# The last two halves of a streamed cross attention: order of units, attended values, sums, division and weight loads

**Profile.** The page is one execution under the profiler, slowest core; times in us unless marked ns, Lnnn a source line. Parts: engine busy times, 40 slices in busy tenths (PEclk is TensorE's granted clock), DMA queues, the critical chain, the costliest instruction groups (busy, mean ns, idle before and its releaser), DMA issues.

```text
span 2414.7 us, 48019 instructions
## 1 busy us (share of the span) xinstructions
PE 2360.6 (98%) x16490; PEld 1854.1 (77%) x16490; DVE 1708.7 (71%) x3489; ACT 1917.9 (79%) x4928; POOL 505.0 (21%) x592
## 2 busy tenths in 40 slices
PE   7999999999999999999999999999999999999886
PEld 5787787777777778778778778778778777777664
DVE  5777777777777777777777777777677777766346
ACT  3888888888888888888888888888888888888324
POOL 2131131131131131121221221221221221220000
PEclk8999999999999999999999999999999999999988
DMA  6444444444444444444443443444444444443600
GB/s 178 131 105 106 130 107 106 129 105 107 128 110 105 124 112 104 124 114 102 124 116 100 125 118 99 125 116 103 123 115 104 124 112 107 119 103 93 241 5 10
DMA packets 180778, 272.07 MB, mean 113 GB/s; under 512 B 61062, under 2 KB 94342, under 8 KB 173110
## 3 DMA queue, kind: packets, MB, share of 16 engines
q1 hardware_dynamic: 175638, 264.53, 41.4%
q10 hardware_dynamic: 4896, 4.46, 0.6%
HBM read 104.83 MB, written 9.05 MB: 47 GB/s over the span
## 4 chain that ended last, share of the span: by engine, by line
PE 92%; issue 5%; DVE 1%; ACT 1%; POOL 1%; DMA 0%; SPq 0%; POOLq 0%; DVEq 0%; ACTq 0%
PE ps_proj L1149 21%; PE ps_proj L1117 21%; PE ps_unit L1209 15%; PE ps_out L1234 14%; PE ps_tile L1187 10%; PE ps_out L1187 5%; PE ps_unit L1287 1%; PE ps_out L1287 1%; PE ps_tile L1128 0%; PE ps_proj L1287 0%; PE ps_unit L1338 0%; ACT probs L667 0%; PE ps_proj L1370 0%; PE ps_proj L1255 0%; PE ps_tile L1287 0%
## 5 line engine op out<-in xcount | busy, mean ns | idle before, releaser
L667 ACT ACTIVATE probs<-ps_unit 128x512 f32<-128x512 f32 x1552 | 935.3, 604 | 343.5 <-PE ps_unit L1209 343.4
L874 DVE TENSOR_REDUCE block_neg_max<-ps_tile 128x1 f32<-128x512 f32 x1046 | 720.7, 689 | 346.1 <-PE ps_tile L1187 319.7
L676 ACT ACTIVATE ps_tile<-ps_tile,block_neg_max 128x512 f32<-128x512 f32 x1046 | 700.2, 669 | 12.4 <-DVE block_neg_max L874 12.4
L1209 PEld LDWEIGHTS ps_unit<-q_stack,k_stack 98*128 98x128 f32 x3104 | 588.9, 190 | 133.0 <-ACT probs L667 4.3
L1209 PE MATMUL ps_unit<-q_stack,k_stack 98*128 98x256 f32 x3104 | 627.6, 284 | 1.4 <-ACT probs L667 1.3
L604 POOL TENSOR_TENSOR o_acc<-o_acc,alpha_cols 128x256 f32<-128x256 f32 x196 | 140.6, 738 | 1710.6 <-DMA alpha_cols<-rows 1701.4
L874 DVE TENSOR_REDUCE block_neg_max<-ps_out 128x1 f32<-128x512 f32 x522 | 359.9, 690 | 167.6 <-PE ps_out L1187 154.4
L1187 PE MATMUL ps_tile<-k_stack,q_stack 96*128 96x512 f32 x1046 | 424.0, 406 | 6.7 <-DMA k_stack<-k_lo 4.5
L1234 PE MATMUL ps_out<-probs,v_sb 128*32 128x256 f32 x6272 | 360.4, 382 | 1.6 <-ACT probs L667 1.6
L676 ACT ACTIVATE ps_out<-ps_out,block_neg_max 128x512 f32<-128x512 f32 x522 | 349.2, 669 | 2.3 <-DVE block_neg_max L874 2.3
L1234 PEld LDWEIGHTS ps_out<-probs,v_sb 128*32 128x32 f32 x6272 | 194.9, 110 | 154.1 <-issue 36.9
(11 more groups left out here) (184 smaller groups left out, 2205.9 us busy)
## 6 DMA issues: line engine op xcount, KB each, us to landing
k_stack<-k_hi SPq DMA_DIRECT2D x784, 128.0 KB, 2.4
ctx_raw<-in_ctx SPq DMA_DIRECT2D x49, 1024.0 KB, 5.4
k_stack<-k_lo SPq DMA_DIRECT2D x392, 128.0 KB, 2.4
alpha_cols<-rows SPq DMA_DIRECT2D x196, 128.0 KB
weight_raw<-in_w_gate_up SPq DMA_DIRECT2D x22, 256.0 KB, 4.7
turned_stats<-stats_t SPq DMA_DIRECT2D x98, 48.0 KB, 4.7
q_stack<-turned_stats SPq DMA_DIRECT2D x196, 8.0 KB, 2.0
integer_weights<-weight_int ACTq DMA_DIRECT2D x22, 128.0 KB, 1.9
```

What stands on the lines that cost most here:

```text
L667: nc.scalar.activation(probs[:, unit % SLOTS, :], unit_bank(h, s), ACT.Exp).then_inc(unit_exped, 1)
L676: nc.scalar.activation(tile_banks[tile % 3], tile_banks[tile % 3], ACT.Exp, bias=block_neg_max[:, eta, tile_column(s):tile_column(s) + 1], ...
L874: nc.vector.tensor_reduce(block_neg_max[:, (r - 1) % 2, tile_column(s):tile_column(s) + 1], tile_banks[tile % 3], AX.X, ALU.max, negate=Tr ...
L1209: last = nc.tensor.matmul(unit_bank(h, s)[:, T * j:T * (j + 1)], k_stack[(h - 3) % KEPT][0:ROWS + 2, head, P * kt:P * (kt + 1)], q_stack[0 ...
```

**Old kernel.**

| what | value |
|---|---|
| time, median of 3 runs (lowest to highest) | 2416.53 us (2414.88 to 2416.89) |
| profiled execution: its time, its span | 2416.53 us, 2414.7 us |
| PE busy | 2360.6 us, 98% |
| ACT busy | 1917.9 us, 79% |
| DVE busy | 1708.7 us, 71% |
| POOL busy | 505.0 us, 21% |
| chain that ended last, PE's share | 92% |

**Computes.**

```python
ln1 = layernorm(x)                                   # x: (256, 512)
q, k, v = ln1 @ w_q.T, ctx @ w_k.T, ctx @ w_v.T       # ctx: (25088, 512); 16 heads of 32
x = x + softmax(q k^T * 32**-0.5) v @ w_o.T           # per head, over all 25088 keys

ln2 = layernorm(x)
q_lat, k_lat, v_lat = ln2 @ Wq_down, ln2 @ Wk_down, ln2 @ Wv_down    # 16 heads of 64
q, k = [lat @ up_c, rope(lat @ up_e)]; v = v_lat @ Wv_up
x = x + softmax(causal(q k^T / sqrt(32))) v @ Wc

xq = fake_quant(layernorm(x))                         # 8 bits, one scale for all
h = fake_quant(silu(xq @ wq(w_gate).T) * (xq @ wq(w_up).T))          # 1408 wide; wq: 8 bits by row
x = x + h @ wq(w_down).T
```

**Change tried.** For the last two halves the order of the units changes from head pair, chunk, key tile to chunk, key tile, head pair, so that both head pairs of one chunk and key tile (a group) come one behind the other. The outputs of the last two halves are done two groups at a time among the units, the output of the half before them in two pieces, each half into a bank of ps_out of its own; for the last half, the second chunk has a bank of its own. The last sum and the division are done by chunk, and the first chunk's projection stands ahead of the last two groups. The softmax sums' inverses get a buffer of their own. The loads of w_o and Wq_down go ahead of the last scores, that of Wc goes behind the projection, and that of the up weights behind Wk_down's. Of the eight groups of gate transposes, four stay among the units and four move behind the projection, where ScalarE copies them.

```diff
-        wo_sb = over("wo_sb", [P, C, D])
-        down_at = spot[0]
+
+        down_at = wk_at
         v_down_at = probs_at + 6 * C * I
         down_sb = [over("down_sb0", [P, C, H * L]), over("down_sb1", [P, C, H * L]),
                    over("down_sb2", [P, C, H * L], at=v_down_at)]
-        gate_t = over("gate_t", [P, C, I], BF16)
-        wc_sb = over("wc_sb", [P, C, D])
+        block = 4 * C * BK
+        assert spot[0] == wk_at + 16 * C * D and ctx_at == spot[0] + 2 * block and NB % 2 == 1
+        wo_sb = over("wo_sb", [P, C, D], at=spot[0] + block)
+        wc_sb = over("wc_sb", [P, C, D], at=spot[0] + block)
+        gate_t = over("gate_t", [P, C, I], BF16, at=ctx_at)
+        inverse_cols = over("inverse_cols", [P, C, T], at=ctx_at + 2 * C * I)
+        assert 2 * C * I + 4 * C * T <= 2 * block
...
         TURNS = len(turn_groups())
-        GATE_TURNS = sum(group[0][0] is gate_q for group in turn_groups())
-        EARLY_TURNS = 3 * GATE_TURNS // 2
-
-        def gate_turn(h, s):
-
-            n = STEPS * (h - HALVES - 1) + s - STEPS // 2 if isinstance(h, int) else -1
-            return n // 3 if n >= 0 and n % 3 == 0 and n // 3 < GATE_TURNS else None
+
+        GATE_TURNS = sum(group[0][0] is gate_q for group in turn_groups()) // 2
+        EARLY_TURNS = 3 * GATE_TURNS
+
+        def turn_bank(n):
+            return (ps_proj if GATE_TURNS <= n < EARLY_TURNS else ps_tile)[:, n % 2, :].bitcast(BF16)
         def turn_source(n):
-            return turn_banks[n % 2][:, 0:P * len(turn_groups()[n])]
+            return turn_bank(n)[:, 0:P * len(turn_groups()[n])]
...
+        def late(n):
+
+            return n >= HALVES - 2
+
+        def unit_place(n, s):
+            return (s % 2, s // 8, s % 8 // 2) if late(n) else (*pair_of(s), s % KT)
+
         def unit_slot(n, jp, a, kt):
-            return (STEPS * n + 8 * jp + 4 * a + kt) % SLOTS
+            return (STEPS * n + (8 * a + 2 * kt + jp if late(n) else 8 * jp + 4 * a + kt)) % SLOTS
+
+        def out_bank(n, a):
+
+            return 1 if n == HALVES - 2 or n == HALVES - 1 and a == 1 else 0
...
+                if h == HALVES:
+                    sync.wait_ge(v_projected, 2 * (HALVES - 2))
+                    sync.dma_start(wo_sb[:], wo).then_inc(wo_landed, 16)
+                    sync.wait_ge(k_projected, 2 * HALVES)
+                    sync.dma_start(down_sb[0][:], wq_down).then_inc(attn_landed, 16)
...
+            sync.wait_ge(inverse_stored, 16 * 4)
             sync.wait_ge(v_projected, 2 * HALVES)
-            sync.dma_start(wo_sb[:], wo).then_inc(wo_landed, 16)
-            sync.wait_ge(inverse_stored, 16 * 4)
-            sync.wait_ge(out_scaled, 2 * HALVES)
             for chunk in range(C):
-                spread_row(inverse_dram, chunk, inverse_landed)
-            sync.wait_ge(unit_scored, STEPS * HALVES)
-            load_integers(1, up_q)
+                spread_row(inverse_cols, inverse_dram, chunk, inverse_landed)
...
             sync.wait_ge(blocks_zeroed, 1)
-            sync.dma_start(down_sb[0][:], wq_down).then_inc(attn_landed, 16)
...
-            for dst, w in ((down_sb[1], wk_down), (cos_sb, cos), (sin_sb, sin), (mask_sb, mask), (wc_sb, wc)):
+            for dst, w in ((cos_sb, cos), (sin_sb, sin), (mask_sb, mask), (down_sb[1], wk_down)):
                 sync.dma_start(dst[:], w).then_inc(attn_landed, 16)
+            sync.wait_ge(unit_scored, STEPS * HALVES)
+            load_integers(1, up_q)
             sync.wait_ge(pair_used, 8 * HALVES)
...
+            sync.wait_ge(attended_projected, QT)
+            sync.dma_start(wc_sb[:], wc).then_inc(wc_landed, 16)
...
-                                        ps_out[:, 0, :], ALU.add).then_inc(out_added, 2)
+                                        ps_out[:, out_bank(half_done, 0), :], ALU.add).then_inc(out_added, 2)
+
+            def divide(chunks, added):
+
+                dve.wait_ge(inverse_landed, 16 * C)
+                dve.wait_ge(out_added, added)
+                nc.vector.tensor_tensor(o_acc[:, chunks, :], o_acc[:, chunks, :], inverse_cols[:, chunks, :], ALU.mult
+                                        ).then_inc(out_divided, 1)
...
-                    n = gate_turn(h, s - 1)
-                    if n is not None:
-                        dve.wait_ge(gate_turned, n + 1)
-                        nc.vector.tensor_copy(turn_target(n), turn_source(n)).then_inc(gate_t_made, 1)
...
-            add_out(HALVES - 1)
-
-            dve.wait_ge(inverse_landed, 16 * C)
-            dve.wait_ge(out_added, 2 * HALVES)
-            nc.vector.tensor_tensor(o_acc[:], o_acc[:], alpha_cols[:], ALU.mult).then_inc(out_divided, 1)
-
-            def residual(projected):
+
+            def move_gate(first, last):
+
+                for n in range(first, last):
+                    dve.wait_ge(gate_turned, n + 1)
+                    nc.vector.tensor_copy(turn_target(n), turn_source(n)).then_inc(gate_t_made, 1)
+
+            add_out(HALVES - 2)
+            move_gate(0, GATE_TURNS // 2)
+            divide(slice(0, 2), 2 * (HALVES - 1))
+            move_gate(GATE_TURNS // 2, GATE_TURNS)
+            dve.wait_ge(out_scaled, 2 * HALVES)
+            for a in range(2):
+                chunk = 2 + a
+                dve.wait_ge(pair_used, 8 * (HALVES - 1) + KT * (a + 1))
+                nc.vector.tensor_tensor(o_acc[:, chunk, :], o_acc[:, chunk, :],
+                                        ps_out[:, out_bank(HALVES - 1, a), T * a:T * (a + 1)], ALU.add
+                                        ).then_inc(out_added, 1)
+                divide(slice(chunk, chunk + 1), 2 * (HALVES - 1) + a + 1)
...
+            def score_unit(h, s):
+
+                n = h - 3
+                jp, a, kt = unit_place(n, s)
+                for j in range(2):
+                    head = HG * a + 2 * jp + j
+                    last = nc.tensor.matmul(unit_bank(h, s)[:, T * j:T * (j + 1)],
+                                            k_stack[n % KEPT][0:ROWS + 2, head, P * kt:P * (kt + 1)],
+                                            q_stack[0:ROWS + 2, HP * (n % 2) + head, :], start=True, stop=True)
+                last.then_inc(unit_scored, 1)
...
-                    if s == (1 if h <= HALVES else 3) and in_range(h, 4, LAST):
-                        output(h - 4)
-
-            def output(half_done):
-
-                need(pe, out_added, 2 * half_done)
-                pe.wait_ge(v_made, KT * (half_done // 2 + 1))
-                pe.wait_ge(unit_exped, STEPS * (half_done + 1))
-                for a in range(2):
-                    for kt in range(KT):
-                        for j in range(HG):
-                            head = HP * (half_done % 2) + HG * a + j
-                            last = nc.tensor.matmul(ps_out[DH * j:DH * (j + 1), 0, T * a:T * (a + 1)],
-                                                    v_sb[half_done // 2 % 2][:, kt, DH * head:DH * (head + 1)],
-                                                    probs[:, unit_slot(half_done, j // 2, a, kt),
-                                                          T * (j % 2):T * (j % 2 + 1)],
-                                                    start=(kt == 0), stop=(kt == KT - 1))
-                        last.then_inc(pair_used, 1)
-
-            halves(pe, half)
-            output(HALVES - 1)
+                    if s == 1 and in_range(h, 4, HALVES):
+                        output(h - 4, 0, 2 * KT)
+
+            def output(n, first, end):
+
+                need(pe, out_added, 2 * (n if out_bank(n, first // KT) == 0 and not late(n) else 0))
+                pe.wait_ge(v_made, KT * (n // 2 + 1))
+                for g in range(first, end):
+                    a, kt = g // KT, g % KT
+                    if late(n):
+                        pe.wait_ge(unit_exped, STEPS * n + 2 * (g + 1))
+                    elif g == first:
+                        pe.wait_ge(unit_exped, STEPS * n + 8 + (4 if end == KT else 8))
+                    for j in range(HG):
+                        head = HP * (n % 2) + HG * a + j
+                        last = nc.tensor.matmul(ps_out[DH * j:DH * (j + 1), out_bank(n, a), T * a:T * (a + 1)],
+                                                v_sb[n // 2 % 2][:, kt, DH * head:DH * (head + 1)],
+                                                probs[:, unit_slot(n, j // 2, a, kt), T * (j % 2):T * (j % 2 + 1)],
+                                                start=(kt == 0), stop=(kt == KT - 1))
+                    last.then_inc(pair_used, 1)
+
+            for h in range(HALVES + 1):
+                half(h, h % 4, h // 4)
+
+            def turn_gate(n):
+
+                if n == 0:
+                    pe.wait_ge(ident_bf_made, 1)
+                    pe.wait_ge(integers_landed[0], 16)
+                need(pe, gate_t_made, n - 1)
+                turn_group(n, gate_turned)
+
+            def attended(t, c):
+
```

(107 more changed lines are left out.)

**Estimate beforehand.** Bound: ScalarE's exponentials feeding TensorE in the last two halves, then the serial work up to the latents. Minus 1.7, minus 9.7, plus 1.0 and plus 0.6 made minus 9.8 us: 2406.7 us, range 2402.5 to 2411.5.

**Effect.** The kernel needs nearly the same time, 0.24% more.

The kernel after the change takes 2423.12 us (median; 2420.36 to 2424.61) against 2416.26 us before (2414.88 to 2418.7) on the same chip: ratio 1.0024, 95% interval 1.0017 to 1.0032. It is slower by about 6.9 us, where 9.8 us less were forecast. The profiled execution took 2422.75 us, its span 2421.0 us.

The account below looks back on a forecast made before the run.

Parts of the forecast that it names:

- The late up weights: Before the transposes: up weights, asked for once all units are scored, behind the key weights, may land just late, plus 0.6 us.
- The inverse sums: Behind the last exponential: sum and division of one chunk, about 1.0 us, with no term for a wait for these sums.
- The other outcome: Moved weight transfers ahead of row statistics and inverse sums: division and transposes wait some 11 us, about 2418 us; slower: 0.02.
- The exponentials: Last two halves: 19.3 us plus 2 us of starving with products cut into pieces, end near 2250.4, minus 1.7 us.
- From the last exponential to the projection's end: One group 0.5, one chunk's sum and division 1.0, four projection products 1.8: 3.4 us instead of 13.1, minus 9.7.
- From the projection to the latents: Four more transposed weight groups, copied by ScalarE, 3 us, of which the norm hides about two: plus 1.0 us on 9.0.

**Why the prediction was wrong.**

**The main cause.** The change was forecast to save 9.8 us and cost 6.9. It put the request for the up weights behind thirteen small ones and one for 2 MB of Wk_down. They landed at 2269.0 us instead of 2258.4, behind the projection, and TensorE's transposes waited for them. With the up weights asked for ahead of those loads and nothing else changed, the kernel took 2418.64 us instead of 2423.12. In the kernel before, that request alone moved behind the attention weights made 2425.5 us of 2416.3. Of the 16.7 us between the forecast and the result, this wait and a second one, of the division for the inverse sums, make 10.4: with both taken away the kernel took 2412.75 us. The other 6.3 are terms that were forecast too large, a saving of 9.8 us where 3.5 were left.

**The late up weights: the step that was sized worst.** The prediction saw this wait and gave it 0.6 us. Asking for the up weights first gave 4.5 us, and 9.0 us where the division did not wait either (2421.75 to 2412.75). The prediction named the key weights ahead of the up weights and left out the issuing: ten requests for slices of 4 to 8 KB took SP about 0.6 us each (one 1.37), while one for 2 MB took 0.43 us. The request went out at 2257.0 us instead of 2249.1, when the last unit was scored. TensorE waited 3.4 us; had the projection ended at 2253.8, as forecast, it would have waited 15. Nor was the wait needed where it stands: the first transposes that it held up are the four groups that the change moved behind the projection, and they read the gate weights. The first transpose of the up weights starts 4.5 us behind them, so a wait set there could, by estimate, have hidden the whole 3.4 us; no run tried this.

**The inverse sums: taken as there in time.** The forecast let the division start while the exponentials ran. The factors landed only at about 2253.4 us, 9.1 us after VectorE was ready for them. Before, the division was ready only at 2256.8 us, so a landing a few microseconds earlier cost nothing. The prediction counted what the change took off the engines' path and did not work out when the row of transfers behind the sums would end. It is long: the store of the statistics lands (2236.1), the next rows and scale factors are requested, the inverse sums are stored (2241.05, landed 2244.96) and spread by four requests up to 2247.17, and these land 6.2 us later. Taking this wait away alone left 2421.75 us, since the up weights fixed the end anyway. Taking it away together with the request's move gave 2412.75: against 2418.64 with the request moved alone, 5.9 us. So the two waits hid one another: alone 1.4 us (within the spread of the runs) and 4.5 us, together 10.4.

**The other outcome was named, with a mechanism that is a part of the cause.** The prediction gave 2418 us to weight transfers moved forward that would hold up statistics and inverse sums, and a chance of 0.02 to a slower kernel. Part of that happened: behind w_o and Wq_down the statistics of the half before took 10.8 us to land instead of 3.6, the gate weights were asked for later, and the last statistics, right behind these, landed in 6.65 us instead of 4.3. That is 2.3 us, and they lie on the path that ended last, since SP goes from that landing at 2236.07 us to the up weights' request through requests and landings alone. It is the smaller part: the fourteen requests put ahead took 9.2 us. No run put w_o and Wq_down back, so what they cost is not shown.

**The exponentials: no gain shown.** The forecast was 1.7 us less, from cutting TensorE's big products into pieces. In the profile after the change, from the third unit's exponential to the end of the last one it took 2228.78 to 2250.48, 21.7 us; before 2229.71 to 2252.06, 22.35. That is 0.65 us less, but with both waits taken away it was 23.0 us. TensorE's granted clock differs at the start of the stretch. Before, and with both waits away, it fell to 0.50 of full speed there, the lower of its two levels (1.2 GHz); in the profile after it was 1.00 (2.4 GHz). In all three TensorE had stood idle in pieces of 0.3 to 0.7 us just before; why the clock fell in two of them is not shown. The windows are of the kernel before, the one with both waits away, and the one after (us, then busy times by engine, then the granted clock, DMA share and GB/s):

```profile
2230.00:2232.00 2.00, 2.00 (x24) 1.07 (x20) 1.19 (x10) 0.99 (x3) 0.00 (x0) 0.50 1.08 369
2228.00:2230.00 2.00, 2.00 (x24) 0.67 (x16) 0.02 (x1) 0.00 (x0) 1.08 (x2) 0.50 0.96 318
2228.00:2230.00 2.00, 2.00 (x35) 1.07 (x34) 0.86 (x9) 2.00 (x5) 0.00 (x0) 1.00 0.45 126
```

The product of 5.28 us that the prediction started from is such a case; a product of the same size took 3.59 us later in the same profile. With the waits away the first piece, half a product, took 3.64 us, where the kernel after took 1.93. Besides, ScalarE still stood idle in small pieces in the kernel after (0.8 us at several places), once where TensorE waited for the statistics of the last half.

**From the last exponential to the projection's end: 3.4 us forecast, 7.9 without the waits.** The prediction left one group and four of sixteen projection products behind the last exponential. But the last two groups go together (1.0 us), only the first chunk's four products stand ahead of them, and the other twelve (5.4 us) stand behind them in the program, whether their data are there or not; TensorE ran them in that order in every trace. The first chunk's products themselves ended 1.5 us behind the last exponential. So this part was worth 5.2 us (13.1 to 7.9) and not 9.7.

**From the projection to the latents: plus 1.0 forecast, plus 1.8 measured.** With neither wait it took 10.9 us instead of 9.05. The eight groups of weight transposes that now stand here, four more than before, go in turns between TensorE and ScalarE with 0.6 to 1.3 us of waiting at each of four turns, and the norm's transposes stand behind all of them.

So even with both waits gone the sum of these stretches was -2.7 us in the profiled run (+0.7 for the exponentials in that run, -5.2, +1.8). By the medians the kernel was 3.5 us faster than before, ratio 0.9986 (0.9977 to 0.9995). That profile also entered the stretch 3.3 us earlier than the profile before, so the effects of the edits are taken from the medians and not from single spans.

**The clock.** After the idle 4.9 us TensorE's granted clock was the lower of its two levels, 1.2 GHz, in the profile's windows (columns as above):

```profile
2252.00:2254.00 2.00, 0.00 (x0) 0.00 (x0) 0.63 (x2) 0.00 (x0) 0.00 (x0) 0.74 0.41 107
2254.00:2256.00 2.00, 0.98 (x1) 0.50 (x2) 1.67 (x5) 0.00 (x0) 0.00 (x0) 0.50 0.14 20
2256.00:2258.00 2.00, 2.00 (x4) 0.67 (x2) 0.00 (x0) 0.00 (x0) 0.00 (x0) 0.50 1.04 262
```

The first four projection records took 3.75 us there, and 1.98 us where the division did not wait and the granted clock was the higher level, 2.4 GHz. The wait thus cost 1.8 us more than its own length, all hidden, since the up weights landed later still.

**Two slips of adding, without effect.** The 3.4 us forecast from the last exponential to the projection's end add up to 3.3 by their own terms (0.5, 1.0 and 1.8), and 19.3 plus 2 us of exponentials from 2228.8 us end at 2250.1 and not 2250.4.

**What to carry to other kernels.**

When a change shortens the engines' path, work out anew when each transfer on it is requested and lands: what had slack becomes the end. Count the requests ahead of it in the issuing queue, small ones too, and ask for what is needed first as soon as its trigger fires. Two waits in series can hide one another, so that removing either shows little: try both at once and each alone before putting a cause aside. TensorE and SP ran their work in the order of the program in every trace here, so only what is written ahead of a wait is done ahead of it: set each wait directly ahead of the first instruction that needs it.

**What the runs showed of the hardware.**

The spread of the inverse sums was slow for its size. It is four requests, 512 KB in all, and while they run alone the mean busy share of the DMA engines is 0.26. In the kernel before, two windows (columns as above), the first with this spread alone under way, the second with the weight loads:

```profile
2248.00:2250.00 2.00, 2.00 (x17) 1.54 (x14) 1.05 (x2) 2.00 (x6) 0.00 (x0) 1.00 0.26 70
...
2256.00:2258.00 2.00, 0.00 (x0) 0.00 (x0) 1.88 (x2) 0.00 (x0) 0.00 (x0) 1.00 1.15 440
```

That is 70 GB/s at a share of 0.26, where the weight loads reach 440 GB/s. The Trainium skill, in "DMA: Bandwidth & Descriptors", section "Why a DMA increments its semaphore by 16 and not by 1", says that a transfer uses the largest number of engines up to 16 that divides the slowest dimension (not counting those of size 1) of both access patterns. The source here begins with a dimension of 4 rows and the target with 128 partitions, which makes 4 of 16 engines by that rule, and the trace's share of 0.26 agrees. That a source split otherwise would be faster was not tried.

The same 1,408 KB of up weights took 7.7, 8.2, 10.3, 11.4, 12.0 and 14.8 us to land in the six kernels measured. The three longest are those with 2 or 3 MB of other weights asked for in the last 4 us or so ahead. But the two kernels that ask for them directly behind the load of x took 10.3 and 8.2 us, so the order of the requests alone does not fix the time of landing.
